# A fused token-mixer, Mamba and expert kernel: the widening projections and the residual in f16 products of parts, the store in three transfers, new order tables

### What is the reference?

```python
xz = x @ W_in                        # 256 -> 1024: the widening projections
x_in, z = xz[..., :D_IN], xz[..., D_IN:]
...                                  # conv of 4 taps and silu on x_in, then the scan over 16 states
y = y * silu(z)
h = x + y @ W_out                    # the residual is the same x
```

### What does the change do?

From the second item on, `X2T` holds a high and a low f16 part (ScalarE writes the high, VectorE subtracts it from the PSUM value to make the low), `WIN` is a high and a low f16 part, scaled by a power of two, and each product becomes three (high-high, high-low, low-high). The residual adds both parts with an f16 identity. The scale is undone in the conv taps (`in_taps`, once) and in the silu of z. The first item uses the f32 weight as before, now placed in slots of `W2` that are filled later; the f16 parts are made while the first item runs (`in_max`, `in_top`, `in_scale`, `in_split`, `in_low`). The store is issued for each block of 128 tokens when its last sum is done. All order tables are rearranged, and the filler matmuls ahead of `widen_z.0` become 5.

```diff
-        WIN = sb("WIN", [P, KB, 2 * DIN])
+        WIN = sb("WIN", [P, 2, KB, 2 * DIN], F16)
...
-        X2T = sb("X2T", [P, 2, KB, T])
+        X2T = sb("X2T", [P, 2, 2, KB, T], F16)
...
 # PE, turn_x2
-                        pe.wait_ge(x2t_copied, KB * i + kb)
+                        pe.wait_ge(x2_lowed, KB * (i - 1) + kb)
...
 # PE, widen_x (widen_z likewise)
-                        mm = matmul(wide_in(i, m), WIN[:, kb, m * P:(m + 1) * P], X2T[:, i % 2, kb, :], kb, KB)
+                        if i == 0:
+                            mm = matmul(wide_in(i, m), win_f(kb)[:, m * P:(m + 1) * P], X2F[:, kb, :], kb, KB)
+                            continue
+                        for t, (a, b) in enumerate(((0, 0), (0, 1), (1, 0))):
+                            mm = matmul(wide_in(i, m), WIN[:, a, kb, m * P:(m + 1) * P], X2T[:, i % 2, b, kb, :],
+                                        3 * kb + t, 3 * KB)
...
 # PE, mamba_out
-                        mm = nc.tensor.matmul(mamba_out(tb)[:, kb * P:(kb + 1) * P], X2T[:, i % 2, kb, own], IDENT[:, :],
-                                              start=False, stop=(kb == KB - 1))
+                        for part in range(2):
+                            mm = nc.tensor.matmul(mamba_out(tb)[:, kb * P:(kb + 1) * P], X2T[:, i % 2, part, kb, own],
+                                                  IDENT16[:, :], start=False, stop=(kb == KB - 1 and part == 1))
...
 # ACT
+                elif stage == "in_split":
+                    kb, = k
+                    act.wait_ge(win_scaled, 1)
+                    act.wait_ge(gate_widened, M)
+                    a.activation(win_f(kb), win_f(kb), ACT.Copy, scale=TOPI[:, 6:7]).then_inc(win_timed, 1)
+                    act.wait_ge(win_timed, kb + 1)
+                    a.activation(WIN[:, 0, kb, :], win_f(kb), ACT.Copy).then_inc(win_high, 1)
...
 # DVE
+                elif stage == "in_max":
+                    kb, = k
+                    dve.wait_ge(win_in[kb], 16)
+                    v.tensor_reduce(TOPI[:, kb:kb + 1], win_f(kb), AX, ALU.max, apply_absolute_value=True).then_inc(win_maxed, 1)
...
+                elif stage == "in_taps":
+                    dve.wait_ge(tapped, M)
+                    dve.wait_ge(conv_made, M)
+                    v.tensor_scalar(CHAN[:, :, 0:TAPS], CHAN[:, :, 0:TAPS], TOPI[:, 7:8], None, ALU.mult).then_inc(taps_scaled, 1)
+                elif stage == "x2low":
+                    kb, = k
+                    dve.wait_ge(x2t_copied, KB * i + kb + 1)
+                    v.tensor_tensor(X2T[:, i % 2, 1, kb, :], turned(i, kb), X2T[:, i % 2, 0, kb, :], ALU.subtract)\
+                        .then_inc(x2_lowed, 1)
...
 # POOL
+                elif stage == "in_scale":
+                    pool.wait_ge(topi_in, 1)
+                    g.partition_all_reduce(TOPI[:, 3:4], TOPI[:, 2:3], P, bass.bass_isa.ReduceOp.max).then_inc(topi_out, 1)
+                elif stage == "in_low":
+                    kb, = k
+                    pool.wait_ge(win_high, kb + 1)
+                    g.tensor_tensor(WIN[:, 1, kb, :], win_f(kb), WIN[:, 0, kb, :], ALU.subtract).then_inc(win_lowed, 1)
...
 # SP, store
-                    sp.wait_ge(y_added, TB * NX * (i + 1))
-                    sp.dma_start(out[i].rearrange("(b p) d -> p b d", p=P), Z[:, i % 2]).then_inc(stored[i % 2], 16)
+                    for tb in range(TB):
+                        sp.wait_ge(y_added, TB * (NX * (i + 1) - 1) + tb + 1)
+                        sp.dma_start(out[i].rearrange("(b p) d -> p b d", p=P)[:, tb, :], Z[:, i % 2, tb, :])\
+                            .then_inc(stored[i % 2], 16)
```

More of the change, by code:

```diff
@@ L53 @@
     "SP": """
[L54 to L59, removed]
+        w1_load.0 w1_load.1 w1_load.2 w1_load.3 w2_plain.1 w1_load.4 w2_plain.3 w2_plain.5 w1_load.5 w1_load.6
+        w1_load.7 w2_load.0 w2_load.2 x_load+ w2_load.4 c_rows c_load.0 w1_again.0 w1_again.1 c_load.1 w2_load.6
+        w1_again.2 w1_again.3 w1_again.4 c_load.2 w1_again.5 c_load.3 w1_again.6 c_load.4 c_load.5 c_load.6
+        w1_again.7 w2_again.0 w2_again.2 w2_plain.7 c_load.7 txt_load+ c_load.8 c_load.9 c_load.10 c_load.11
+        x_load++ c_load.12 w2_again.4 c_load.13 c_load.14 c_load.15 w2_again.6 c_rows+ c_load.0+ c_load.1+
     """,
@@ L67 @@
[L67 to L70, removed]
+        widen_x.1 widen_x.2 widen_x.3 dbc delta.0 delta.1 delta.2 delta.3 widen_z.0 widen_z.1 cast.0 widen_z.2
+        cast.1 y_add.0 widen_z.3 cast.2 cast.3 y_add.1 cast.4 y_add.2 y_add.3 cast.5 project.0+ y_add.4 cast.6
@@ new lines @@
+        y_add.5 cast.7 project.1+ y_add.6 project.2+ cast.8 y_add.7 project.3+ cast.9 y_add.8 cast.10 mix.0+
+        y_add.9 cast.11 mix.1+ y_add.10 turn_mixed+ cast.12 mix_out+ y_add.11 cast.13 turn_x2.0+ y_add.12
+        cast.14 y_add.13 turn_x2.1+ cast.15 y_add.14 widen_x.0+ y_add.15 y_add.16 widen_x.1+ widen_x.2+
+        mamba_out.0 widen_x.3+ mamba_out.1 mamba_out.2 dbc+ delta.0+ delta.1+ delta.2+ turn_z.0.0 turn_z.0.1
+        turn_z.0.2 delta.3+ logits.0 up.0.0 cast.0+ widen_z.0+ up.0.1 up.1.0 up.1.1 up.2.0 up.2.1 down.0.0
@@ L71 @@
+        down.0.1 down.0.2 down.1.0
     """,
     "ACT": """
[L73 to L80, removed]
+        tok_exp.0 tok_exp.1 tok_exp.2 ew_exp tok_exp.3 ytt x2t.0 x2t.1 tap.0 tap.1 u.0 tap.2 tap.3 u.1 u.2 u.3
@@ new lines @@
+        dt abs.0 a_prep abs.1 abs.2 abs.3 ex sz.0 ln sz.1 decay.0 y_init w1_split.0 decay.1 w1_split.1 sz.2
+        decay.2 w1_split.2 decay.3 sz.3 w1_split.3 w1_split.4 decay.4 decay.5 in_split.0 decay.6 tok_exp.0+
+        in_split.1 w1_split.5 decay.7 w1_split.6 tok_exp.1+ decay.8 tok_exp.2+ decay.9 tok_exp.3+ decay.10
+        w1_split.7 w2_split.0 decay.11 ytt+ decay.12 decay.13 x2t.0+ w2_split.2 w2_split.4 decay.14 decay.15
+        x2t.1+ tap.0+ tap.1+ tap.2+ tap.3+ u.0+ u.1+ w2_split.6 u.2+ u.3+ dt+ abs.0+ abs.1+ abs.2+ high.0 abs.3+
@@ L81 @@
+        ex+ lg_exp.0 silu.0.0 silu.0.1 ln+ silu.0.2 hi.0.0 silu.0.3 silu.1.0 hi.0.1 silu.1.1 silu.1.2 silu.1.3
+        y_init+ silu.2.0 silu.2.1 decay.0+ silu.2.2 silu.2.3 hi.2.0 hi.2.1
     """,
     "DVE": """
-        mask tok_kv.0 tok_kv.1 tok_kv.2 tok_kv.3 pick tok_y.0 tok_y.1 w1_max.0 w1_max.1 w1_max.2 tok_stats
-        tok_norm w1_max.3 tok_x2 w1_max.4 w1_max.5 w1_max.6 w1_max.7 conv.0 conv.1 conv.2 conv.3 w2_max.0
-        w2_max.2 w2_max.4 w1_top bc xb.0 xb.1 xb.2 xb.3 w2_max.6 ope del w1_scale w2_top db.0.0 scan.0.0 db.0.1
@@ L86 @@
[L86 to L94, removed]
+        tok_kv.0 mask tok_kv.1 tok_kv.2 tok_kv.3 tok_y.0 tok_y.1 pick w1_max.0 in_max.0 w1_max.1 w1_max.2
+        tok_stats tok_norm tok_x2 w1_max.3 w1_max.4 w1_max.5 conv.0 conv.1 conv.2 conv.3 w1_max.6 w2_max.0
@@ new lines @@
+        w1_max.7 w1_top bc w2_max.2 xb.0 xb.1 xb.2 xb.3 w2_max.4 ope del w1_scale db.0.0 scan.0.0 w2_max.6
+        db.0.1 scan.0.1 db.1.0 in_max.1 scan.1.0 db.1.1 scan.1.1 in_top db.2.0 w2_top scan.2.0 db.2.1 scan.2.1
+        w2_scale db.3.0 scan.3.0 db.3.1 scan.3.1 in_scale db.4.0 scan.4.0 db.4.1 scan.4.1 db.5.0 scan.5.0 db.5.1
+        scan.5.1 db.6.0 scan.6.0 db.6.1 scan.6.1 tok_kv.0+ db.7.0 scan.7.0 in_taps tok_kv.1+ db.7.1 scan.7.1
+        db.8.0 scan.8.0 db.8.1 tok_kv.2+ scan.8.1 db.9.0 scan.9.0 tok_kv.3+ db.9.1 scan.9.1 db.10.0 scan.10.0
@@ new lines @@
+        db.10.1 tok_y.0+ scan.10.1 db.11.0 tok_y.1+ scan.11.0 db.11.1 scan.11.1 db.12.0 tok_stats+ tok_norm+
+        scan.12.0 db.12.1 tok_x2+ x2low.0+ scan.12.1 db.13.0 scan.13.0 db.13.1 scan.13.1 db.14.0 scan.14.0
+        db.14.1 scan.14.1 db.15.0 scan.15.0 db.15.1 x2low.1+ scan.15.1 conv.0+ finish.0 finish.1 conv.1+
+        out_stats.0 out_stats.1 conv.2+ out_stats.2 conv.3+ out_norm bc+ xb.0+ zn.0.0 zn.0.1 zn.0.2 xb.1+ low.0
+        xb.2+ shift.0 xb.3+ ope+ weigh.0 h_scale.0.0 del+ db.0.0+ h_scale.0.1 z scan.0.0+ add.0.0 add.0.1
@@ L95 @@
+        db.0.1+ h_scale.2.0 scan.0.1+
     """,
     "POOL": """
[L97 to L100, removed]
+        pow1 pow2 w1_scale w1_low.0 c_times.0 w1_low.1 c_times.1 w2_scale w1_low.2 in_scale c_times.2 w1_low.3
@@ L101 @@
+        c_times.3 c_times.4 w1_low.4 c_times.5 w1_low.5 w1_low.6 c_times.6 c_times.7 in_low.0 c_times.8 in_low.1
+        w1_low.7 c_times.9 w2_low.0 beta c_times.10 c_times.11 pow1+ pow2+ w2_low.2 c_times.12 c_times.13 beta+
+        c_times.14 w2_low.4 c_times.15 pow3 pow4 w2_low.6 low_h.0.0 low_h.0.1 low_h.2.0
     """,
@@ L104 @@
     "SP": """
-        c_load.2- c_load.3- c_load.4- c_load.5- c_load.6- c_load.7- c_load.8- c_load.9- c_load.10- txt_load
-        c_load.11- c_load.12- x_load+ c_load.13- c_load.14- c_load.15- c_rows c_load.0 c_load.1 store--
+        c_load.2- c_load.3- c_load.4- c_load.5- c_load.6- c_load.7- c_load.8- c_load.9- txt_load c_load.10-
+        c_load.11- x_load+ c_load.12- c_load.13- c_load.14- c_load.15- c_rows c_load.0 c_load.1 store--
     """,
     "PE": """
-        cast.1- down.1.1-- up.3.0-- down.1.2-- widen_z.1- cast.2- down.2.0-- up.3.1-- down.2.1-- widen_z.2-
@@ L110 @@
```

(89 more changed lines are left out.)

73 lines of the change are left out of this document (37 added, 36 removed).

### What did one profiled run look like?

One profiled execution on the slowest core, in us unless ns is written; L12 is line 12 of the kernel. 1 busy time (PEld: TensorE's weight loads), 2 busy tenths in 40 slices (PEclk: granted clock), 3 DMA queues, 4 the chain that ended last, 5 costly groups with the idle time before them and its releaser, 6 DMA issues. The chain is left out here.

```text
span 1712.7 us, 24351 instructions
## 1 busy us (share of the span) xinstructions
PE 1541.9 (90%) x8786; PEld 1089.2 (64%) x8786; DVE 1367.8 (80%) x2117; ACT 1098.7 (64%) x1727; POOL 856.3 (50%) x490
## 2 busy tenths in 40 slices
...
GB/s 268 84 111 57 16 12 139 107 100 24 86 136 78 91 14 136 118 95 29 84 138 78 91 14 135 119 94 29 84 142 79 80 22 137 113 100 11 1 1 10
...
## 3 DMA queue, kind: packets, MB, share of 16 engines
...
## 5 line engine op out<-in xcount | busy, mean ns | idle before, releaser
L444 PE MATMUL YP<-W,HH 128*128 128x256 f16 (+1 forms) x3840 | 628.9, 315 | 9.6 <-POOL HH L1176 6.6
L444 PEld LDWEIGHTS YP<-W,HH 128*128 128x128 f16 (+1 forms) x3840 | 509.6, 135 | 101.1 <-POOL HH L1176 13.7
L444 PE MATMUL HP<-ZNT,W 128*128 128x384 f16 x3072 | 556.3, 333 | 10.9 <-ACT HF L746 9.2
L1137 POOL TENSOR_TENSOR ST<-ST,CB 128x1536 f32<-128x1536 f32 x128 | 448.1, 3501 | 107.1 <-DVE ST L947 106.6
L947 DVE TENSOR_TENSOR_SCAN ST<-DA,MP 128x768 f32<-128x768 f32 x256 | 448.1, 1750 | 21.1 <-ACT DA L720 6.5
L1176 POOL TENSOR_TENSOR HH<-HF,HH 128x768 f16<-128x768 f32 x128 | 218.2, 1730 | 461.8 <-DVE HF L1019 461.8
L444 PEld LDWEIGHTS HP<-ZNT,W 128*128 128x128 f16 x3072 | 302.4, 100 | 229.2 <-issue 33.3
L720 ACT ACTIVATE DA<-DEL,CHAN 128x383 f32<-128x383 f32 x512 | 270.5, 602 | 54.1 <-DVE ST L947 53.3
L934 DVE TENSOR_TENSOR MP<-DU,MP 128x768 f32<-128x768 f32 x256 | 245.1, 957 | 15.7 <-PE MP L444 3.5
L746 ACT ACTIVATE HH<-HP,UNSCALE 128x384 f32<-128x384 f32 x256 | 142.8, 579 | 169.3 <-PE HP L444 87.5
L1066 DVE SCALAR_TENSOR_TENSOR Z<-YP,COMB,Z 128x256 f32<-128x256 f32 x384 | 166.8, 474 | 82.5 <-PE YP L444 81.6
...
## 6 DMA issues: line engine op xcount, KB each, us to landing
...
CB<-rows_c SPq DMA_DIRECT2D x128, 192.0 KB, 3.1
...
```

Of the source, the lines that this page charges most:

```text
L444: return nc.tensor.matmul(out_, lhsT, rhs, start=(k == 0), stop=(k == n - 1))
L1137: g.tensor_tensor(ST[:, s % RING], ST[:, s % RING], CB[:, n % CBS, :].unsqueeze(1).to_broadcast([P, M, T]), ALU.mult).then_inc(hc_made, 1)
```

### What were the times without the change?

| | before |
|---|---|
| median (3 runs) | 1704.38 us (1703.21 to 1711.1) |
| profiled execution | 1714.48 us, span 1712.7 us |
| TensorE busy | 1541.9 us (90%) |
| VectorE busy | 1367.8 us (80%) |
| ScalarE busy | 1098.7 us (64%) |
| GpSimd busy | 856.3 us (50%) |
| widening matmuls, all passes, output in MP | 244 records, 92.8 us busy |
| store of an item's output | 384 KB, 2.5 us from issue to landing |
| load of WIN | 1024 KB, 6.9 us |
| mean granted TensorE clock | 0.953 |

### Did it help?

New time over old: 1.0151, so slower.

The changed kernel takes 1732.55 us (median of 5 runs, 1729.41 to 1736.66) against 1704.38 us before: ratio 1.0151, 95% interval 1.0122 to 1.018, some 28 us slower.

A forecast was written before the change was run, and what follows sets the result against it. The prediction took TensorE to bound the kernel from the second item on. It summed 1704 - 24 (TensorE's saving) - 0.5 (last store) + 4 (first item's new work) = 1684 us, range 1668 to 1697.

The forecast's parts named there:

- the new work in the first item was to show 4 us: First item: maxima, scale, splitting and low parts cost some 5 us on each of three engines, 4 us of it showing.
- the new order of the tables is nothing either way: Order tables of the engines: their rearrangement counted as no gain or loss, with a few us of uncertainty.
- TensorE bounds it, so its saving comes off nearly whole: From the second item on: TensorE, busy 189.5 of 200 us, sets the time; 3.4 us saved in each of seven items.
- 24 were forecast: Widening and residual on TensorE: f16 passes save 2.8 and 0.6 us an item, 7 x 3.4 = 24 us.
- the estimate of 0.10 us for an f16 pass of the residual: Residual on TensorE: 12 f16 passes at 0.10 us take 1.2 us instead of 1.8, saving 0.6 us an item.
- The reading of TensorE's waits in the first scan: First 300 us: TensorE, 69% busy from 100 to 200 us, mostly waits for VectorE's scan products, 24.4 us in 330.
- The strongest way to the other side: x2's subtraction adds 2 us of waiting an item, weight setup 12 us at the start: 1706 us; chance of slower 0.05.
- The last store in thirds: End of the kernel: the last output store, issued in thirds, ends perhaps 0.5 us earlier.

### Why was the prediction wrong?

It forecast 1684 us, 20 us faster; the kernel took 1732.55 us, 28 us slower than 1704.38.

- **The main cause: GpSimd's changes between reductions and elementwise work.** The changed tables put two reductions over partitions (0.38 us each) between elementwise instructions of the first item's scan. GpSimd then stood idle 5.97, 6.89, 6.86 and 7.12 us, 26.8 us together, each time from a MODIFY_POOL_CONFIG of its sequencer on, and the first scan grew by 26.7 us, from 124.1 to 150.8. VectorE waited 4.06 and 9.61 us for the two results, and TensorE 17.5 us for GpSimd's product behind them. With the two reductions replaced by elementwise adds in the same places the first scan took 129.4 us and the kernel 1713.55; with all work kept and the three reductions put one behind the other it took 1713.45 us. By the medians both take away 19 of the 28 us. In the kernel before, moving its own second reduction behind the second product with C, and nothing else but the stage that reads it, cost 13.6 us, for 7.18 and 7.25 us of idle time. The Trainium skill, GPSIMD Engine Reference, section 2.1 (Instruction dispatch), says that the first call to a freshly loaded kernel of GpSimd pays about 6 us with no visible instruction. The trace agrees on the way over: 5.97 and 6.86 us after the change, 7.18 us in the kernel before with the moved reduction. The way back to elementwise work costs as much here, 6.89, 7.12 and 7.25 us.
- **The step that failed first: the new work in the first item was to show 4 us.** The prediction priced maxima, scaling, splitting and low parts at 5 us on each of three engines. As a sum of durations that was near: on VectorE the two maxima take 1.21 us each and the scaling of the taps 3.34, scaling and splitting 2 x (1.15 + 1.06) = 4.4 us on ScalarE, the two low parts 2 x 2.13 = 4.3 us on GpSimd. What was put at nothing is the idle time around the reductions, which is in no instruction's duration. With the reductions together the first scan took 128.4 us, 4.3 more than before, and with the adds 129.4, 5.3 more: about the 4 us that were to show. No run tries the new work without the new order, so this agreement is not shown to be its price.
- **The step "the new order of the tables is nothing either way" failed as well.** Only one reduction is new. The other, for w2, was moved by the new table from behind the first one into the scan, and two of the four idle times stand around it. For the steady tables the step held: the kernel before under the new ones took 1706.52 us, ratio 1.0008.
- **The step that failed in the steady state: TensorE bounds it, so its saving comes off nearly whole.** The saving was sized well: the passes of the widening fell from 97.0 to 79.3 us over the span and the residual's from 14.8 to 10.0, together 22.5 us, where 24 were forecast, and the estimate of 0.10 us for an f16 pass of the residual came out (23 passes took 2.3 us). TensorE's busy time as a whole fell by 10.0 us only; among what grew are the passes that sum the first item's scan, from 53.2 to 61.6 us, in the stretch where the granted clock fell from 0.91 to 0.76. But TensorE's 95% of busy time was no bound. With half of the widening's f32 passes left out of the kernel before, 5.7 us an item, it took 1713.38 us, not 40 us less but 7 more than the 1706.13 measured beside it. With two of three f16 products left out of the changed kernel with the reductions together, it took 1723.12 us, not 40 us less but 10 more than with all three. In both runs the saved time turned into waits. VectorE by itself is no bound either: without two of the convolution's taps, 4.9 us of its work an item, the kernel before took 1706.14 us, ratio 1.0004.
- **The reading of TensorE's waits in the first scan was off.** The prediction had TensorE wait there mostly for VectorE's products, 24.4 us in the first 330. That is the largest entry, but under a third of the 83 us of waits. From 100 to 200 us of the kernel before, the largest is the one for GpSimd's product with C, 11.0 us against 8.7, and it is this wait that grew to 17.5 us at one place.

```profile
PE HP L444 <- POOL ST L1137: 11.0, 5, 4.5
PE MP L444 <- DVE MP L934: 8.7, 5, 3.0
```

- **The strongest way to the other side, 2 us of new waiting an item for the low part of x2 and 12 us at the start for the setup of the weight, 1706 us in all, had the right places only in part.** A wait for the subtraction exists: under the old steady tables the second transpose of x2 waits up to 4.6 us for it, and the kernel took 1757.69 us. Under the new ones it isn't among TensorE's waits from 600 to 1400 us, and with the subtractions left out (reductions together) the kernel took 1711.37 us against 1713.45. The start did lose time, but by the idle time around the reductions and not by the setup's work.
- The last store in thirds was to end 0.5 us earlier: it landed 1.8 us after issue instead of 2.5, and was not tried by itself.

What stays open: with the reductions together the changed kernel is still 1.0043 (1.0024 to 1.0063) of the kernel before, some 7 to 9 us. The nearest pair of profiles is this kernel (1714.9 us) and the kernel before under the new steady tables (1705.61 us). The gating of the first scan starts at 190.1 and 187.1 us, the first `h2` at 310.8 and 304.8, the last at 1635.8 and 1626.2: of 9.6 us, 6.0 are there when the first item's `h2` starts, and 3.6 come in the seven items behind it. The executions of the kernel before range from 1696.04 to 1714.48 us, so one pair of profiles is a hint and no proof. Nor did a run find the chain that sets the 188 to 189 us of an item; the runs show only that neither TensorE's nor VectorE's work alone does.
